# K and V of a cross-attention layer projected on 64-row tiles, side by side

**Profile.** One profiled execution on the slowest core, in us unless ns is written; L12 is line 12 of the kernel. 1 busy time (PEld: TensorE's weight loads), 2 busy tenths in 40 slices (PEclk: granted clock), 3 DMA queues, 4 the chain that ended last, 5 costly groups with the idle time before them and its releaser, 6 DMA issues.

```text
span 860.3 us, 19953 instructions
## 1 busy us (share of the span) xinstructions
PE 817.8 (95%) x7517; PEld 544.9 (63%) x7517; DVE 636.8 (74%) x1571; ACT 589.0 (68%) x1109; POOL 344.0 (40%) x344
## 2 busy tenths in 40 slices
PE   5868999999999999999999999999999999999987
PEld 4735666666666666666666667666666666665543
DVE  6746679777887788777887788777977777787600
ACT  4510777788677877787677867787777867776652
POOL 6436430775139530774148431863058420200000
PEclk9865899999999999999999999999999999999965
DMA  4770767056651758065742667075633646070000
GB/s 141 162 105 4 118 151 115 19 75 150 98 95 17 118 139 142 5 89 147 112 71 36 98 150 134 2 113 144 116 45 52 110 52 116 8 115 2 27 1 13
DMA packets 49887, 73.30 MB, mean 85 GB/s; under 512 B 13160, under 2 KB 43384, under 8 KB 49792
## 3 DMA queue, kind: packets, MB, share of 16 engines
q1 hardware_dynamic: 49104, 72.03, 46.4%
q10 hardware_dynamic: 688, 0.00, 0.0%
HBM read 25.78 MB, written 6.87 MB: 38 GB/s over the span
## 4 chain that ended last, share of the span: by engine, by line
PE 88%; DVE 7%; ACT 2%; issue 2%; DMA 1%; POOL 0%; SPq 0%; DVEq 0%; ACTq 0%
PE found L636 24%; PE mixed L654 23%; PE sides L354 18%; PE scores L615 12%; DVE piece_max L813 4%; PE sides L561 3%; PE sides L580 2%; PE sides L597 2%; PE sides L585 1%; PE scores L354 1%; ACT probs L782 1%; DMA text<-in_x 1%; PE sides L592 1%; DVE bn L892 1%; PE sides L573 1%
## 5 line engine op out<-in xcount | busy, mean ns | idle before, releaser
L813 DVE TENSOR_REDUCE piece_max<-found 128x1 f32<-128x400 f32 (+2 forms) x1024 | 540.9, 565 | 138.9 <-PE found L636 135.3
L782 ACT ACTIVATE probs<-scores 128x512 f32<-128x512 f32 x832 | 452.2, 596 | 167.8 <-PE scores L615 165.3
L636 PE MATMUL found<-k_rows,q_rows 51*128 51x400 f32 (+1 forms) x1024 | 339.3, 401 | 14.5 <-issue 7.2
L615 PE MATMUL scores<-q_rows,k_rows 51*128 51x256 f32 x1664 | 304.2, 315 | 8.1 <-ACT probs L782 8.1
L636 PEld LDWEIGHTS found<-k_rows,q_rows 51*128 51x128 f32 x1024 | 191.6, 190 | 155.9 <-DVE piece_max L813 99.1
L654 PE MATMUL mixed<-probs,v_rows 128*17 128x256 f32 x3328 | 228.2, 393 | 0.2 <-ACT probs L782 0.2
L615 PEld LDWEIGHTS scores<-q_rows,k_rows 51*128 51x128 f32 x1664 | 209.3, 189 | 20.5 <-ACT probs L782 14.7
L654 PEld LDWEIGHTS mixed<-probs,v_rows 128*17 128x17 f32 x3328 | 77.4, 98 | 79.7 <-issue 22.3
L364 POOL TENSOR_SCALAR audio<-audio,mean_var,rstd 128x256 f32<-128x256 f32 x91 | 110.1, 1221 | 24.2 <-DVE rstd L917 21.7
L1012 POOL TENSOR_TENSOR rstd<-var_eps,minus_half 128x13 f32<-128x13 f32 x8 | 19.6, 2456 | 172.7 <-DVE var_eps L901 172.7
L1047 POOL CAST audio_hi<-audio_t 128x512 fp32r<-128x512 f32 (+1 forms) x49 | 27.7, 566 | 96.7 <-ACT audio_t L732 96.7
(11 more groups left out here) (102 smaller groups left out, 672.1 us busy)
## 6 DMA issues: line engine op xcount, KB each, us to landing
k_rows<-k_parts SPq DMA_DIRECT2D x384, 100.1 KB
audio<-in_ctx SPq DMA_DIRECT2D x24, 512.0 KB, 5.3
q_rows<-q_scratch SPq DMA_DIRECT2D x48, 128.0 KB, 4.1
q_scratch<-q_parts SPq DMA_DIRECT2D x8, 512.0 KB, 7.2
text<-in_x SPq DMA_DIRECT2D x8, 256.0 KB, 2.6
residual<-in_x SPq DMA_DIRECT2D x8, 256.0 KB, 4.0
out_dram<-result SPq DMA_DIRECT2D x8, 256.0 KB, 2.6
k_rows<-bias_scratch SPq DMA_DIRECT2D x64, 13.0 KB
```

Of the source, the lines that this page charges most:

```text
L615: mm = nc.tensor.matmul(scores[:, at % SCORE_BANKS, T * j:T * (j + 1)], k_rows[first:first + ALL_ROWS, 2 * q + j, P * c:P * (c + 1)], q_ro ...
L636: nc.tensor.matmul(found[:, at % FOUND_BANKS, 0:hi - lo], q_rows[first:first + ALL_ROWS, b % 2, pair, P * c:P * (c + 1)], k_rows[first:fir ...
L782: nc.scalar.activation(probs[:, k % PROBS, 2 * T * half:2 * T * (half + 1)], scores[:, at % SCORE_BANKS, :], ACT.Exp)\
L813: nc.vector.tensor_reduce(piece_max[:, q % 2, TC * (2 * (j % 2) + j // 2) + c, piece:piece + 1], found[:, at % FOUND_BANKS, 0:width], AX.X ...
```

**Starting point.**

| what | before |
|---|---|
| median time of 3 runs | 855.59 us (854.99 to 861.38) |
| time of the profiled execution | 862.08 us |
| its span | 860.3 us |
| TensorE busy | 817.8 us, 95% |
| VectorE busy | 636.8 us, 74% |
| ScalarE busy | 589.0 us, 68% |
| GpSimd busy | 344.0 us, 40% |
| chain that ended last: PE, DVE, ACT | 88%, 7%, 2% |
| busy in 300 to 400 us: PE, DVE, ACT | 99.69, 80.02, 75.86 us |

**Reference program.**

```python
# x (8, 256, 256), audio_kv (8, 1601, 256), 16 heads of 16
a = _layer_norm(audio_kv, ln_gamma, ln_beta)
Q = (hidden_states @ Wq.T).reshape(B, Tt, HEADS, HEAD_DIM).transpose(0, 2, 1, 3)
K = (a @ Wk.T).reshape(B, Ta, HEADS, HEAD_DIM).transpose(0, 2, 1, 3)
V = (a @ Wv.T).reshape(B, Ta, HEADS, HEAD_DIM).transpose(0, 2, 1, 3)
scores = jnp.einsum('bhtd,bhsd->bhts', Q, K) * scale
scores = jnp.where(mask, scores, jnp.float32(-jnp.inf))
attn = jax.nn.softmax(scores, axis=-1)
out = jnp.einsum('bhts,bhsd->bhtd', attn, V)
out = out.transpose(0, 2, 1, 3).reshape(B, Tt, D) @ Wo.T
return hidden_states + jnp.tanh(gate) * out
```

**Patch.** K and V are contracted in four groups of 64 dimensions instead of two of 128. The audio is laid out with low keys on partitions 0 to 63 and high keys on partitions 64 to 127, so that one unit computes two key ranges, one on each half of the array's rows, into the two side banks. A batch has 11 such paired units (4 of K, 7 of V, the last of V with one side only) in place of 21 single ones. The order within two steps changes for all: scores and searches of the even step, half of the paired unit, scores and searches of the odd step, the other half, the mix, then the other side units. Audio and two weights are turned by plain matmuls against an identity, into either half of the output's partitions. In the first batch the second half of K has a buffer of its own, and Q is loaded before the next batch's text and audio. Two small buffers are merged with others.

```diff
+WHOLE = 2
+LOW_CHUNKS = SC // 2
+GROUPS = D // TILE
+K_EDGES = ((0, 384, 768), (0, 418, WIDE))
+PRODUCTS = [(g, a, b) for g in range(GROUPS) for a, b in ((0, 0), (0, 1), (1, 0))]
...
-    1: "XT0 XT1", 3: "O3- QT0", 5: "XT2 XT3", 7: "A0- XT4", 9: "XT5 QP0", 11: "QP1 ", 13: "XT6 K0",
-    15: "K1", 17: "O0 K2", 19: "K3", 21: "F0-", 23: "F1-",
-    25: "V0 V1", 27: "V2 V3", 29: "O1 V4", 31: "V5 V6", 33: "V7", 35: "V8", 37: "V9",
-    39: "K4", 41: "K5", 43: "O2 K6", 45: "K7", 47: "V10", 49: "V11", 51: "V12",
+    1: "XT0 XT1", 3: "O3- QT0", 5: "XT2 XT3", 7: "A0- XT4", 9: "K0", 11: "XT5 QP0", 13: "XT6 XT7",
+    15: "K1", 17: "O0 QP1", 19: "V0", 21: "F0-", 23: "V1", 25: "V2", 27: "F1-", 29: "O1",
+    31: "V3", 33: "V4", 35: "V5", 39: "K2", 43: "O2", 45: "K3", 47: "V6",
...
-MIXED_COPY = {2 * -(-SC * (q + 1) // 2) % STEPS: q for q in range(QUADS)}
+MIXED_COPY = {2 * -(-SC * (q + 1) // 2) % STEPS + 1: q for q in range(QUADS)}
...
+        def project(outs, stationary, moving, first, last):
+            for at in range(first, last):
+                g, a, b = PRODUCTS[at]
+                for par, out in outs:
+                    mm = nc.tensor.matmul(out, stationary(par, a, g), moving(par, b, g),
+                                          start=(at == 0), stop=(at == len(PRODUCTS) - 1))
...
+        def parts_of_k(n, half):
+            return k_first if n == 0 and half == 1 else k_parts
...
+                if b == -1:
+                    load_q(0)
                 if exists(b + 2):
                     load_text(sp, b + 2)
                     load_audio(sp, b + 2)
-                if exists(b + 1):
+                if exists(b + 1) and b >= 0:
                     load_q(b + 1)
...
+            def turn(out, of, unity):
+                return nc.tensor.matmul(out, of, unity, start=True, stop=True)
...
+                    for j in range(first // P, min(first // P + 4, LOW_CHUNKS)):
+                        for par in range(2):
+                            mm = turn(side[half_rows(par), P * j - first:P * (j + 1) - first],
+                                      audio[:, j + LOW_CHUNKS * par, dims], ident[:, :])
...
+                for k in range(0, STEPS, 2):
+                    units = side_units(b, k) + side_units(b, k + 1)
+                    pairs = [u for u in units if u[0] in PAIRED and b >= 0]
+                    middle = len(PRODUCTS) // 2
+                    qk(b, k)
+                    for kind, index, n, at in pairs:
+                        free_side(b, at)
+                        paired(kind, index, n, at, 0, middle)
+                    qk(b, k + 1)
+                    for kind, index, n, at in pairs:
+                        paired(kind, index, n, at, middle, len(PRODUCTS))
                     for step in MIXES.get(k, ()):
                         of = b - (k == 0)
                         if exists(of):
                             mix(of, step)
-                    for kind, index, n, at in side_units(b, k):
+                    for kind, index, n, at in units:
+                        if (kind, index, n, at) in pairs:
+                            continue
                         free_side(b, at)
-                        unit(kind, index, n, at)
...
-                        if piece == 0 and half == 1:
-                            for q in range(2):
-                                act.wait_ge(quad_in[q], DMA * QUAD_DMAS)
```

More of the change, by code:

```diff
@@ L113, with side_banks @@
 PER = {k: sum(u[1] == k for u in UNITS) for k in {u[1] for u in UNITS}}
+def side_banks(order, banks):
+    places, single, pair = {}, 0, 0
+    for at in order:
+        if UNITS[at][1] in PAIRED:
+            places[at] = (pair, pair + 1)
+            pair = (pair + 2) % banks
+        else:
+            places[at] = (single,)
+            single = (single + 1) % banks
+    return places
 HIGH_BY_ACT = 4
@@ L138, with steps_of, last_side_use @@
 Q_DMAS = 2 * len(Q_ROWS)
-def first_slot(at):
-    return FIRST_UNITS.index(at) % (SIDE_BANKS + SCORE_BANKS)
 def last_first_unit(slot, at=None):
     before = FIRST_UNITS if at is None else FIRST_UNITS[:FIRST_UNITS.index(at)]
-    return [first for first in before if first_slot(first) == slot][-1:]
+    return [first for first in before if slot in FIRST_PLACES[first]][-1:]
+def steps_of(kind):
+    return 2 if kind in PAIRED else 1
+def last_side_use(at, bank, b):
+    for back in range(0, 2):
+        for n in range(at - 1 if back == 0 else len(UNITS) - 1, -1, -1):
+            if bank in PLACES[n] and 0 <= b - back + UNITS[n][3] < B:
+                return n, -back
+    return None
 def last_use(entries, at, banks, b):
@@ L312, in is_first, with bank_of, half_rows, k_piece @@
             return n == 0 and UNITS[at][3] == 1
+        def bank_of(slot):
+            return sides[:, slot, :] if slot < SIDE_BANKS else scores[:, slot - SIDE_BANKS, :]
         def side_bank(at, n):
[L315 to L318, removed]
+            return [bank_of(slot) for slot in (FIRST_PLACES if is_first(n, at) else PLACES)[at]]
+        def half_rows(par):
+            return slice(TILE * par, TILE * (par + 1))
+        def k_piece(index, par):
+            half, piece = divmod(index, KPIECES)
+            lo, hi = K_EDGES[par][piece], K_EDGES[par][piece + 1]
+            to = P * LOW_CHUNKS * par + lo
+            return half, lo, hi, slice(to, min(to + hi - lo, S))
+        def v_chunk(index, par):
+            c = index + LOW_CHUNKS * par
+            return c, P if c < SC - 1 else SLAST
+        def v_sides(index):
+            return (0, 1) if index < LOW_CHUNKS else (1,)
         def searches(b, k):
@@ L348, in split_audio, with weight_banks @@
                                  ALU.subtract).then_inc(audio_low, 1)
[L350 to L360, removed]
+        def project(outs, stationary, moving, first, last):
[4 more added lines that the diff above has]
+                                          start=(at == 0), stop=(at == len(PRODUCTS) - 1))
+                    if at == len(PRODUCTS) - 1:
+                        yield mm
+        def weight_banks(n):
+            return ((found[:, 1, :], found[:, 2, :]), (found[:, 0, :], scores[:, 1, :]),
+                    (scores[:, 0, :],), (mixed[:, :],))[n]
         def normalise(engine, c):
@@ L517, in free_first @@
                 _, kind, index, _ = UNITS[at]
-                pe.wait_ge(k_low if kind == "K" else taken[kind], index + 1)
+                pe.wait_ge(k_low if kind == "K" else taken[kind], steps_of(kind) * (index + 1))
             def free_side(b, at):
                 if b == -1:
[L523 to L527, removed]
-                    return
@@ L529, in free_side @@
[L529 to L539, removed]
-                if kind == "V":
[L541 to L550, removed]
@@ new lines, in free_side @@
+                    for slot in FIRST_PLACES[at]:
+                        for last in last_first_unit(slot, at):
+                            free_first(last)
+                        if slot == SIDE_BANKS + 1:
+                            pe.wait_ge(taken["W"], 4)
+                            pe.wait_ge(w_low, 2)
+                    return
+                for bank in PLACES[at]:
+                    last = last_side_use(at, bank, b)
+                    if b == 0 and (last is None or last[1] < 0):
+                        for first in last_first_unit(bank):
+                            free_first(first)
+                    elif last is not None:
+                        _, kind, index, d = UNITS[last[0]]
+                        pe.wait_ge(taken[kind], steps_of(kind)
+                                   * (PER[kind] * (b + last[1] + d - (kind == "K")) + index + 1))
@@ new lines, in paired @@
+            def paired(kind, index, n, at, first, last):
+                banks = side_bank(at, n)
+                if kind == "V":
+                    outs = [(par, banks[par][0:v_chunk(index, par)[1], 0:D]) for par in v_sides(index)]
+                    ends = project(
+                        outs,
+                        lambda par, a, g: (audio_hi, audio_lo)[a][half_rows(par), g, P * index:P * index + v_chunk(index, par)[1]],
+                        lambda par, b, g: (w_hi, w_lo)[b][half_rows(par), 1, g, :], first, last)
+                else:
+                    half, piece = divmod(index, KPIECES)
+                    if half == 0 and first == 0:
+                        pe.wait_ge(audio_low, PER["XT"] * n + GROUPS * (piece + 1))
+                    if index == 0 and n == 0 and first == 0:
@@ L551, in unit @@
                         pe.wait_ge(w_low, 2)
                         pe.wait_ge(even_pad, 2)
[L553 to L568, removed]
+                    outs = [(par, banks[par][:, 0:k_piece(index, par)[2] - k_piece(index, par)[1]]) for par in range(2)]
@@ new lines, in paired, with unit @@
+                    ends = project(
+                        outs,
```

(153 more changed lines are left out.)

127 lines of the change are left out of this document (70 added, 57 removed).

**After the run.** The kernel now needs 15.8% more time.

| | before | after |
|---|---|---|
| median time | 856.91 us (854.99 to 861.38, 4 runs) | 994.3 us (989.54 to 1001.71, 4 runs) |
| ratio | | 1.158 (1.153 to 1.163) |
| span of the profiled execution | 860.3 us | 993.3 us |
| first search starts at | 52.2 us | 64.0 us |
| one batch, mean of five | 95.4 us | 113.2 us |

The kernel became slower by 137 us. A batch is measured from the start of one turning of text (`sides<-ident,text`, once a batch) to the next. The second such start came at 95.1 us before and at 102.8 after, so the start of the program lost 7.7 us; the rest was lost in the batches.

The account below looks back on a forecast made before the run. TensorE was taken to bound the steady state, losing time at changes between 51-row and 128-row work. Per batch 8.8 less 0.7 less 6.8 gave 1.3 us, 9 in seven; with 10 at the start, 855.6 became 836 us, range 800 to 874.

Parts of the forecast that it names:

- this cost: Double steps with two rounds of scores and searches together: second round waits, 0.45 us in each of 15, 6.8 us a batch.
- The prediction's case on the other side: Paired matmuls overlap only partly, bunched rounds wait 0.9 us in each of 15 double steps: near 884 us; slower given 0.29.
- the other terms: Per batch, 8.8 us gained from fewer mode changes, 0.7 lost on V's last unit; 10 us gained at the start.
- The gain from fewer changes of row mode: TensorE's 26 side-unit visits a batch between 51-row and 128-row work lose about 0.34 us each; nearly all go, 8.8 us.
- the paired matmuls run side by side: K and V on half the rows: if both halves run side by side, the streamed columns stay the same.
- the last V fills one half only: V's last paired unit uses one half of the array, adding 0.7 us a batch.
- the sum: Whole kernel: 855.6 less 9 in seven batches less 10 at the start, about 836 us.
- The 7.2 us gap before the first search: Program start: gap mostly goes with Q loaded first, K's second half waits less; 10 us gained together.

**Why the prediction was wrong.**

The prediction was 836 us, a little faster than 856.9; the kernel took 994.3.

**The main cause: in 15 of the 26 double steps of a batch (two steps each) both rounds of scores and searches follow one another, with the mix and the side units after them.** The second round waits for exponentials and maxima, and then ScalarE and VectorE wait for the mix and the units. This order alone, in the kernel before with nothing else changed, took 1011.6 us against 859.7. In the changed kernel, putting the mix back between the two rounds in the 15 double steps without K or V took 943.9 us, 50 less than 994.3, the largest part of the 137 that a run gave back; TensorE's time between one score or search and the next, 41.6 us a batch (26.4 before), fell to 30.3. The prediction had this cost, but sized it at 0.45 us for each of 15 double steps, 6.8 us a batch, as an estimate without working; it was 1.07 each, 16.1 us a batch (2.09 us between the scores and searches of such a double step, 1.02 in one of before). Both halves of the second round wait, each for an exponential, 0.49 us apart, and the time that ScalarE then stands idle isn't made up in the rounds that follow: it has two banks to work ahead on, and no more. The prediction's case on the other side had 0.9 us for it, and was nearly right in that, but gave its end as 884 us because it held the other terms to be gains.

**The gain from fewer changes of row mode was oversized.** It was set at 8.8 us a batch, from 0.34 us lost in a visit to V, times 26. Entering does get cheaper: 0.24 us from the last score or search to the mix before (6.2 us for 26 starts), 0.14 to a paired V after (2.7 for 19). But the time from scores and searches to all other kinds went from 12.7 to 10.0 us a batch, and without the wait of 2.1 us for K's second piece to 7.9, a gain of 4.8; K and V themselves took no less (21.4 and 22.2). The Trainium skill, TensorEngine Tiling (Array Packing), Key Properties, states that a change of tiling mode drains TensorE; the entries of 0.24 and 0.14 us agree in direction, and differ by some 0.1 us here.

**That the paired matmuls run side by side was right**: two started every 0.12 us. It was no gain either, since K and V stream the same columns on half the rows; and the last V fills one half only, which the prediction counted at 0.7 us (K and V together took 0.8 more). No run put the pairing alone into the kernel before; this rests on the two traces.

**The turning was left out of the sum.** 52 plain matmuls for 26 transposes take 6.5 us a batch for 3.2; put into the kernel before alone, they took it from 859.7 to 879.9 us.

**A wait that the new places of the units made was not seen.** K's second piece comes one double step after the last turned audio; TensorE waited 2.15 us for GpSimd's split in every batch, and in three of seven then ran for some 4 us at a granted clock of 0.50 to 0.61. Moving that piece one double step later gave back 13 us (980.9), and 17 on top of the mix put back in the 15 double steps (927.0 for 943.9).

**The start became longer, not shorter.** The 7.2 us gap before the first search was taken for a gain of 10 us with K's second half. It went, but K and V of the first batch are now all computed first, so the first search starts at 64.0 us instead of 52.2, and the first maximum at 70.1 instead of 53.0, after the statistics of 13 chunks on VectorE (chain of the kernel after, and then of the one before):

```profile
60.65 2.27 PE scores L414 x22
62.94 0.91 ACT v_rows L859 x2
63.88 1.05 DVE v_rows L965 x2
64.93 0.66 DVE bn L1004 x2
...
69.89 0.21 DVE mean_var L1009 x2
70.11 0.46 DVE piece_max L922
```

```profile
52.96 0.57 DVE piece_max L813
```

Before, searches ran between the pieces of K's second half. Up to the second batch's turning of text the start lost 7.7 us.

With the mix put back in the 15 double steps without K or V and K's second piece moved later (927.0 us), 67 of the 137 us remain. The turning (20 us alone) and the start (7 us) are 27 of them. The other 40 were not taken apart by a run, and their cause is not shown. The trace of that run has 4.0 us a batch still between scores and searches and 1.2 more at the mix. The 4.0 stand almost wholly in the four double steps that hold no side work at all: 1.90 us in each, against about 1.0 in the other 22. The change emptied them when it gathered K and V into 11 units.

**What to carry to other kernels.**

Before work is put together to save changes of mode, ask what the other engines do meanwhile: here each round gave ScalarE and VectorE about as much as two and three banks hold, and the mix and the side units between the rounds were what let them work. A unit that takes all banks of its pool at once gives up the overlap with the copies out of it, so each must be placed a long way behind the unit before it. Two halves of the array side by side didn't make these matmuls cheaper, as each had half the rows of the whole one: the columns to stream were the same (22.2 us a batch for 21.4).

**What the runs showed of the hardware that was not expected.**

- Small instructions of TensorE came at nearly one average spacing: 0.059 us in the turning by plain matmuls (32 in 1.90 us), 0.058 in paired V (two each 0.117 us), 0.062 in the mix (16 in 0.99 us), though their columns differ (128, 256, 256). Single starts are closer, down to 0.01 us apart on the two halves, and one V matmul on 128 rows also started every 0.12 us, so that this is one limit isn't shown.
- The same wait of 2.15 us on TensorE, at the same place in seven batches, was followed by 4.42 us at a granted clock of 0.61, 0.61 and 0.50 in three of them and of 1.00 in four. One batch of a trace doesn't show what a wait costs. In the run with K's piece later, waits of 1.14 us took its place, and the granted clock was 1.00 over the 4.42 us behind each of the seven.
